# Rows of 272 floats in place of 258 in the table of slots and in the buffers that feed it

## The diff under test

The row is 14 floats longer, so that rows of 1088 bytes follow each other where rows of 1032 bytes did. The 14 floats are transferred with the rest and never read; those of `h_sb` are set to zero by one more memset at the head of GpSimd's list, and the counts of that list go up by one.

```diff
-    DX = D + 2
+    DX = D + 16
...
             c = Chain(pool, S["const"])
+            c.done(pool.memset(h_sb[:, :, D + 2:], 0.0))
             c.done(pool.memset(ident[:], 0.0))
...
-            c.done(pool.iota(pads[:, D::2], pattern=[[P, NPAD]], base=TOPK * B * T - 1, channel_multiplier=1,
+            c.done(pool.iota(pads[:, D:D + 2 * NPAD:2], pattern=[[P, NPAD]], base=TOPK * B * T - 1, channel_multiplier=1,
                              allow_small_or_imprecise_dtypes=True))
...
-            act.wait_ge(S["const"], 3)
+            act.wait_ge(S["const"], 4)
...
-            pe.wait_ge(S["const"], 2)
+            pe.wait_ge(S["const"], 3)
...
-                v.scalar_tensor_tensor(row_i[:, col:col + 1], x[:, D + 1:DX], tile_e[:, ds(t, 1)], x[:, D:D + 1],
+                v.scalar_tensor_tensor(row_i[:, col:col + 1], x[:, D + 1:D + 2], tile_e[:, ds(t, 1)], x[:, D:D + 1],
                                        ALU.not_equal, ALU.add).then_inc(row_ready[k], 1)
...
-N_CONST = 33
+N_CONST = 34
```

## What the kernel has to compute

```python
h = _layernorm(x) * (1 + ca) + sa
x = x + ga * attention(h)        # 16 heads, 4 sink keys and a window of 128 keys
h = _layernorm(x) * (1 + cb) + sb
# mixture of experts on h, 16 experts, two per token:
shared = silu(h @ ws_gate) * (h @ ws_up) @ ws_down
scores = sigmoid(h @ gate_w.T)
topk_w, topk_idx = top_k(scores, 2)
topk_w = 2.5 * topk_w / topk_w.sum(-1)
routed = sum over the two experts e of topk_w[e] * (silu(h @ w_gate[e]) * (h @ w_up[e])) @ w_down[e]
x = x + gb * (routed + shared)
```

## Baseline

| what | value |
|---|---|
| time, median of 3 | 323.49 us (322.05 to 323.55) |
| profiled execution | 324.01 us, span 322.2 us |
| PE busy | 264.7 us, 82% of the span |
| DVE busy | 231.9 us, 72% |
| POOL busy | 202.7 us, 63% |
| ACT busy | 164.5 us, 51% |
| q1 (loads, stores, pads) | 34312 packets, 39.91 MB, 43.8% of 16 engines |
| q0 (scatters) | 6528 packets, 17.90 MB, 16.1% of 16 engines |

### One profiled run, no edit

The page is one execution under the profiler, slowest core; times in us unless marked ns, Lnnn a source line. Parts: engine busy times, 40 slices in busy tenths (PEclk is TensorE's granted clock), DMA queues, the critical chain, the costliest instruction groups (busy, mean ns, idle before and its releaser), DMA issues.

```text
span 322.2 us, 5982 instructions
## 1 busy us (share of the span) xinstructions
PE 264.7 (82%) x1665; PEld 208.4 (65%) x1666; DVE 231.9 (72%) x900; ACT 164.5 (51%) x518; POOL 202.7 (63%) x255
## 2 busy tenths in 40 slices
PE   3899998898999869978977999999999999983000
PEld 3274476766766556746745989899999988872000
DVE  0566788998799868997899755645554778876790
ACT  4043653278226923458124565566665766755440
POOL 6712316848884766738754777566666678867780
PEclk9999999999999999999997999999999999998555
DMA  7929401144734618922265996555558888848993
GB/s 258 346 76 336 154 2 49 69 116 117 210 82 150 196 66 281 247 63 84 83 194 176 236 216 202 161 168 168 176 173 231 256 262 269 276 139 289 333 372 137
DMA packets 41436, 59.78 MB, mean 186 GB/s; under 512 B 5092, under 2 KB 29880, under 8 KB 41404
## 3 DMA queue, kind: packets, MB, share of 16 engines
q1 hardware_dynamic: 34312, 39.91, 43.8%
q0 software_dynamic: 6528, 17.90, 16.1%
q10 hardware_dynamic: 564, 1.59, 1.4%
HBM read 33.57 MB, written 25.80 MB: 184 GB/s over the span
## 4 chain that ended last, share of the span: by engine, by line
PE 41%; DVE 22%; DMA 15%; issue 7%; SPq 5%; POOL 5%; ACT 3%; DVEq 0%; POOLq 0%
PE bank L1268 14%; PE bank L926 7%; PE bank L1278 6%; DMA p_win<-slots 4%; POOL slots L612 3%; DMA slots<-h_sb,slot_i 3%; PE bank L1088 3%; SPq L381 2%; DMA slots<-pads 2%; DVE h_sb L1411 2%; DVE st L1385 2%; PE bank L969 2%; DMA ht<-in_L_attn_x_dram 2%; DMA ys<-pt_win,row_i 2%; PE bank L1063 2%
## 5 line engine op out<-in xcount | busy, mean ns | idle before, releaser
L612 POOL DMA_INDIRECT slots<-h_sb,slot_i x64 | 63.6, 993 | 32.6 <-DVE slot_i L1482 17.1
L1268 PE MATMUL bank<-ht,v_wide 128*128 128x128 f32 x576 | 77.2, 277 | 0.4 <-DVE xs L1433 0.4
L1268 PEld LDWEIGHTS bank<-ht,v_wide 128*128 128x128 f32 x576 | 71.0, 194 | 0.8 <-DVE xs L1433 0.6
L1782 DVE TENSOR_TENSOR act_t<-bank,sg 128x128 f32<-128x128 f32 x72 | 20.9, 290 | 38.9 <-ACT sg L875 38.0
L670 POOL DMA_INDIRECT ys<-y_more,row_i x36 | 35.1, 974 | 18.9 <-ACT y_more L703 15.2
L703 ACT ACTIVATE ht<-bank 128x256 f32<-128x256 f32 x104 | 39.6, 381 | 13.2 <-PE bank L926 12.7
L670 POOL DMA_INDIRECT ys<-pt_win,row_i x36 | 35.0, 973 | 15.7 <-ACT pt_win L703 10.4
L1278 PE MATMUL bank<-w_dn,act_t 128*128 x144 | 43.4, 383 | 1.0 <-DVE act_t L1782 1.0
L926 PE MATMUL bank<-ident,p_win 128*128 128x128 f32 x198 | 36.0, 277 | 5.4 <-ACT p_win L746 1.9
L1122 PE MATMUL bank<-w_route,ht 128*128 128x272 f32 x128 | 36.0, 404 | 2.2 <-DVE act_sb L1423 1.2
L926 PEld LDWEIGHTS bank<-ident,p_win 128*128 128x128 f32 x198 | 25.8, 142 | 18.1 <-issue 7.2
(11 more groups left out here) (263 smaller groups left out, 513.0 us busy)
## 6 DMA issues: line engine op xcount, KB each, us to landing
p_win<-slots SPq DMA_DIRECT2D x67, 129.0 KB
slots<-pads SPq DMA_DIRECT2D x28, 129.0 KB
xs<-in_L_attn_x_dram SPq DMA_DIRECT2D x3, 1024.0 KB
wmod_sb<-ys SPq DMA_DIRECT2D x12, 256.0 KB, 4.8
w_gu<-ys SPq DMA_DIRECT2D x10, 256.0 KB, 3.3
mod_bc<-mod_rows_out SPq DMA_DIRECT2D x4, 512.0 KB, 5.7
w_dn<-in_L_ffn_w_down_dram SPq DMA_DIRECT2D x1, 2048.0 KB, 11.8
h_sb<-ys SPq DMA_DIRECT2D x8, 256.0 KB, 3.8
```

Source lines behind the costliest of these rows:

```text
L612: pool.indirect_dma_start(out=slots, out_offset=bass.IndirectOffsetOnAxis(ap=slot_i[:, k, j:j + 1], axis=0), in_=h_sb[:, j, :], in_offset= ...
L1268: last = mm(bank[2 + k % 2][:, half * P:(half + 1) * P], w_now[:, k, c, half * M:(half + 1) * M], ht[:, k, c, :], start=(c == 0), stop=(c ...
L1782: v.tensor_tensor(act_t[:, k, :], bank[2 + k % 2][:, P:2 * P], sg[:, k, :], ALU.mult)\
```

## On the chip

Run time went down by 0.8%.

The changed kernel took 320.13 us (median of 20 runs, 317.72 to 322.57), the kernel before 322.47 us in the same comparison (20 runs, 320.68 to 328.22). The ratio is 0.992, with a 95% interval of 0.9894 to 0.9946: 0.8% faster, or 2.6 us. The profiled execution took 319.90 us.

What follows compares the result with a forecast made beforehand. The prediction took engines more than transfers as the bound: waits of at most 6.7 us, some 15% coming back, about 1 us, with a memset of up to 0.2 us off the chain, gave 322.6 us, between 319.5 and 324.8.

Steps and rivals of the forecast that it cites:

- The likeliest case: Whole kernel: no change, chance 0.48, with 322.6 us forecast, a small gain probably below the bound; faster had 0.36.
- 15% of 6.7 us of waits: Four chain waits on table transfers: if aligned rows move about 15% faster, some 15% comes back, about 1 us.
- 15% net of the extra bytes: Table transfers: aligned rows assumed to move about 15% faster after allowing for 5.4% more bytes.
- The hint from the GB/s at a given DMA share: Pad stretch: 217 GB/s at 0.92, against 277 at 1.09 and 241 at 0.79, hinting that misaligned writes run slower.
- The sum of 6.7 us: Most that shorter transfers can give back, about 2.9 + 0.8 + 0.4 + 2.6 us, if every wait vanished.
- 2.9 + 0.8 us into attention: VectorE's wait for h at 112 us, 2.89 us, and what its busy 9.21 of 10 us left in 126 to 136.
- 0.4 + 2.6 into the pads and tile loads of the experts: What TensorE's busy time left: 17.64 of 18 us in 174 to 192, 37.45 of 40 in 250 to 290.
- TensorE had been busy 17.64 of 18 us from 174 to 192 us: Around the 6.83 us pad write at 184 us: TensorE had other work, leaving at most 0.4 us to gain.
- VectorE was busy 9.21 of 10 us from 126 to 136 us: Around the 8.17 us scatter at 126 us: VectorE had other work, leaving at most 0.8 us to gain.
- The 5.4% more bytes, the way to the slow side: Slower case, chance 0.16: alignment buys nothing, 22.7 us of links stretch by 1.2 us; with the memset 324.9 us.
- The new memset: Head of GpSimd's list: costs up to 0.2 us there, and not on the chain.

## Looking back

### Why the forecast held, and where it was off

The main cause: with rows of 272 floats (1088 bytes, a multiple of 64) in place of 258 (1032 bytes), writes to the table in DRAM land earlier while other transfers fill the DMA engines, and the kernel gains 2.6 us (320.13 us for 322.47, ratio 0.992). Three runs show that it is where the rows lie in DRAM. Rows of 270 floats (1080 bytes) in place of 272, everywhere or in DRAM alone, brought the time back to the kernel before (ratios 1.0009 and 1.0011), while 272 floats with all SBUF rows pushed 8 bytes off kept the gain (0.9904, interval 0.9866 to 0.9942).

A pair of kernels shows where it is paid: in the attention half, where scatters meet loads of weights. With the weight loads and the writes of spare pad rows moved away from there, the rows of 258 floats reached a ratio of 0.9912 (319.17 us) and the rows of 272 floats 0.9929 (319.05 us): alignment adds nothing that can be told from noise once the transfers are apart. The traces show one way in which it is paid. VectorE may overwrite a tile of h only when that tile's scatters of the batch before have landed. In the trace of the kernel before, the fourth scatter of a group landed 5.6 us after its issue, and VectorE, which had waited 2.89 us, wrote h 0.1 us later. The same scatter and wait took 4.7 and 2.01 us in a second trace of the kernel before, 4.7 and 2.02, and 4.1 and 1.43, in the two traces with 270 floats, and 4.1 and 1.37, and 3.4 and 0.68, in the two with aligned rows. The two groups touch at 4.1 us.

- The likeliest case was taken to be a gain of about 1 us, too small to count as a change. It was 2.6 us (interval 1.7 to 3.4, from the ratio). The range, 319.5 to 324.8 us, held; the kernel before measured 1.0 us less here than the 323.49 us that the forecast set out from.
- The term that was mis-sized is "15% of 6.7 us of waits", about 1 us. It scaled the waits by the saving on a transfer. But a wait is only the tail of a transfer that sticks out behind other work, and what is saved on the transfer comes off the tail in full. From the trace before to the trace after, the scatter that ends the wait at 112 us landed 1.5 us sooner, a quarter of its 5.6 us, and the wait fell by the same 1.5 us, from 2.89 to 1.37, by half. The first of these traces was a bad case: from the second trace of the kernel before, 0.6 us came off either.
- The size of the saving was too small as well. It was taken as 15% net of the extra bytes; with the engines full, a pad row took 66 to 72 ns with 258 floats and 50.0 ns with 272, 25 to 31% less although it is 5.4% longer. The hint from the GB/s at a given DMA share had been read rightly, but was given too little.
- The sum of 6.7 us put 2.9 + 0.8 us into attention and 0.4 + 2.6 into the pads and tile loads of the experts. The second part brought nothing that can be measured: with the transfers of the attention half moved apart, which leaves the code from 160 us on as it was, 272 floats gained nothing over 258 (319.05 and 319.17 us). From the fourth batch's first window maximum to the end of the span the two traces of the kernel before took 180.4 and 180.0 us, and the two with aligned rows 179.8 and 180.9. TensorE had been busy 17.64 of 18 us from 174 to 192 us, as the forecast said, so faster pads there had little to give.
- That VectorE was busy 9.21 of 10 us from 126 to 136 us, and that little was to be had there, held: the wait at 134 us was 0.43 us. The earlier wait, 2.89 us at 112 us, was the place.
- The 5.4% more bytes, the way to the slow side, cost nothing that shows: packets on the hardware queue took 42.5% of the engines' span for 43.8%. The new memset took 0.19 us, as said, and stayed off the chain.
- That the pads' own collision with scatters would be the cost was a theory of ours that fell. With the 12 spare pads alone moved to 45 us the rows of 258 floats gained nothing (ratio 0.9993, 0.996 to 1.0025), and VectorE still waited 2.43 us at 110 us; the scatters there shared the engines with a load of weights.

What stays open is how the 2.6 us divide. The stretch from the third batch's first window maximum to the fourth's took 38.44 and 35.67 us in two traces of the kernel before, and 35.70 and 35.66 with 270 floats, against 35.58 and 34.07 in the two traces with aligned rows and their transfers unmoved, with 34.07 us, the second batch's time, as the floor. The means are 36.4 and 34.8 us, so some 1.5 of the 2.6 us would lie there; but single traces overlap, and where the rest lies no trace shows. Moving the transfers may also have gains and costs of its own: the part behind the fourth batch's first window maximum took 181.1 and 181.5 us in its two traces. Nor was it tried whether another pitch that is a multiple of 64 bytes, or one of 32, would do as well as 1088. Reads were not tried alone, but nothing shows there: from 200 to 280 us, where the hardware queue carries loads, a packet took 64.9 and 63.3 ns in two traces with 258 floats and 64.7 and 64.8 in two with 272.

### What to carry to other kernels

Try a pitch that is a multiple of 64 bytes for rows that are scattered or written to DRAM, even at 5% more bytes: 1088 bytes were better here than 1032 and 1080. In SBUF an offset of 8 bytes made no difference that shows. Look first at which buffer a slow write holds: the gain is the tail that sticks out behind other work, and it shrinks by all that the transfer saves. Moving bulk loads to a time without such writes was worth as much as the alignment here, and the two didn't add up.

### What the runs showed of the hardware

Misaligned rows were slow only where the DMA engines were full. From 130 to 134 us, with all queues together at shares of 0.9 to 1.2, the write of a pad row took 66 to 72 ns when it lay at multiples of 8 bytes in DRAM, and 49 to 50 ns at multiples of 64. Few scatters are enough for that. Here are packets, MB and share from 130 to 132 us with 270 floats in DRAM, and then with the change, which moved no scatter packet in that time:

```profile
q1 hardware_dynamic: 523, 0.50, 118.2%
q0 software_dynamic: 8, 0.01, 1.6%
```

```profile
q1 hardware_dynamic: 707, 0.68, 111.3%
```

By the sum used above, over 2000 ns, that is 72.3 and 50.4 ns. With pads alone, sent one after the other, there was no difference. These are the hardware queue's packets, MB and share from 45 to 48 us, ahead of the first scatter, in the two kernels with pads and scatters apart, 258 floats and then 272:

```profile
q1 hardware_dynamic: 856, 0.79, 79.1%
```

```profile
q1 hardware_dynamic: 849, 0.83, 79.5%
```

By the same sum over 3000 ns that is 44.4 and 44.9 ns a packet. Why the rows differ in the one place and not in the other is not shown; the engines' share was 0.79 here and over 1 there, and scatters were waiting there. A scatter of 128 rows of 258 floats landed 2.4 to 2.7 us after issue with the engines nearly free, and 4.5 to 5.9 us beside a 1 MB load (DMA shares from 104 to 112 us of 0.19 and 0.56).

The Trainium skill, "DMA: Bandwidth & Descriptors", section "Specifications", says that transfers below 512 bytes are read, modified and written. No row here is that short, and rows of 1032 and 1080 bytes were slower all the same with the engines full, by 16 to 22 ns each beside the 50.0 of the change; what the engine does with the ends of such a row no run here shows.
